# The last four groups' attention sums moved from TensorE to VectorE in a recommendation tower on one core

## The chip, the core and the metric

The kernel runs on one core of a Trainium2 chip. A core has TensorE (matrix products), VectorE, ScalarE, GpSimd and SyncE, each with its own instruction stream, and 16 DMA engines that they share. The metric is the device time of one execution in microseconds; lower is better.

## What is computed

For each of 512 samples, 50 table rows of 300 numbers are gathered. Two attentions score each row, a softmax over the 50 rows gives weights, and each attention sums the 50 rows by its weights. The two sums give h (300 numbers); f6 is a product of h; f7 multiplies all 44,850 products of two elements of h by a matrix w7. A final vector of 300 is multiplied with 200 label vectors of each sample, and a small tower of three layers follows. Cut to what matters:

```python
e = stack([tbl_n[ids[:, n]] for n in range(50)], axis=1)            # 512 x 50 x 300
score = exp((x @ w_a + b_a) @ w_b)                                   # two attentions, a mask left out here
q1 = einsum('bne,bn->be', x, softmax(score, axis=1))                 # and q2
h = concatenate([q1, q2], axis=1) @ w5 + b5
f6 = h @ w6 + b6
cross = h[:, iu] * h[:, ju] * g
f7 = cross @ w7 + b7
out8 = concatenate([f6, f7], axis=1) @ w8 + b8
z = einsum('bu,bku->bk', out8, label_embedding)                      # 512 x 200 x 300 labels, 123 MB
y = relu(relu(concatenate([z, dense_ctx], axis=1) @ W1 + b1) @ W2 + b2) @ W3
```

## The kernel before

**The attention.** The samples go in 8 groups of 64. A group's gather puts sample b's rows on two partitions, b and 64+b, with 25 rows ("features") each, so that a group is 25 tiles of 128x300 in the 60-slot buffer `stream`, in 5 batches of 5 features. Per feature VectorE makes two scores (`score`, L708, two multiply-and-add-up instructions) and ScalarE a sum of absolute values for the mask (`abs_sums`, L855). After the last feature VectorE takes the maximum (`maximum`, L714 to L728), ScalarE the softmax's exponentials (`softmax`, L872), and then, batch by batch, VectorE spreads the weights of 5 features over a 128x640 matrix `st` (`weights`, L740), against which TensorE multiplies the five gathered tiles (`sum_batch`, L1081, five products of 128x301, two records each in the trace). The product adds up the features and the two halves of a sample at once. `denominator` (L745), `take_q` (L880), `transpose_q` (L1094), `take_qT` (L888), and for every second group `h_products` (L1102) and `take_h` (L894) follow. Two groups give one block of 128 samples its h, which SyncE and ScalarE store to memory (`h_out` L544, L899) and SyncE loads back in shifted copies as factors (`first`, `second`).

**The sweep over w7.** The main loop has 284 "tiles": for one unit of w7 (750 KB) and one block of samples, VectorE multiplies factors into `cross` (`cross_tile`, L764, for the first 40 tiles also L767), and TensorE makes five products of 128x300 (`multiply`, L1123, ten records). Tiles 0 to 39 are one per unit, then two per unit (two blocks), tiles 238 to 283 again one per unit. `cross` has 5 buffers (CR), so VectorE is at most 5 tiles ahead; w7 has 5 (RAWS), and ScalarE scales a unit's tiles in place two units ahead (`scale`, L909). SyncE issues the loads in program order, each after the tile that frees its buffer.

**What sets the order.** Groups 0 and 1 run before the sweep. `place_attention` hangs every step of groups 2 to 7 on a tile number, for each engine: at tile x an engine does its tile and then the steps listed there, in the order in which they were placed. In the kernel before, one group takes 55 of the 1420 matrix products (11 tiles), and the last sum is at tile 70.

**Labels.** 80 chunks of 1500 KB. Eight are prefetched into buffers that the gathers and the early weights leave free (`PREFETCH`, `HOMES`); each later load waits until VectorE and others are done with the chunk 8 before (`label_load`, L565). 50 chunks are multiplied within the sweep (`LABELS_AT`, one every 3 tiles up to chunk 19), the others behind it.

The lines that end the waits which the prediction speaks of:

```python
        for step, j, b in SCALAR.get(x, ()):        # ScalarE: after tile x, in this order
...
        v, t = TILES[x]
        if t == VISITS[v][1] and v + LEAD < len(VISITS):
            scale(v + LEAD)
```

Of the kernel before, what the change touches and what calls it, by code (L numbers as in the profile page):

```python
# [13 lines left out]
P = 128  # L14
# [105 lines left out]


# [69 lines left out]
def place_attention():  # L191
# [52 lines left out]
    for b in range(NB):  # L244
        weighed(later(x, 10 + 6 * b), j, b)
    divided(later(x, 50), j)
# [8 lines left out]
def scaled(v):  # L255
# [9 lines left out]
SUMMED = {j: max(x for x, steps in TENSOR.items() if ("sum", j, NB - 1) in steps) for j in range(GROUPS - 3, GROUPS)}  # L265
PREFETCH = [(SUMMED[GROUPS - 3] + 2, GROUPS - 3), (SUMMED[GROUPS - 3] + 8, GROUPS - 3),
            (SUMMED[GROUPS - 2] + 2, GROUPS - 2), (SUMMED[GROUPS - 2] + 6, GROUPS - 2)]
PREFETCH += [(H_AT[BT - 1] + 6 + 4 * n, GROUPS - 1) for n in range(SBUFS - len(PREFETCH))]

HOMES = (7, 2, 3, 4, 5, 0, 1, 6)  # L270
# [35 lines left out]
def build(nc, a, out):  # L306

    with ExitStack() as ctx:
# [24 lines left out]
        st = early[:, 2 * EC * E:].rearrange("p (r m s b) -> p r m s b", r=STS, m=GN, s=2)  # L333
        spare = sb("spare", [P, LK * E])
# [27 lines left out]
        last = room[:, :].rearrange("p (k b) -> p k b", b=P)  # L362
        junk = room[:, 0:2 * E].rearrange("p (n e) -> p n e", n=2)
# [61 lines left out]
        s_ws = sem("batches_summed")  # L425
        s_rd = sem("rden_ready")
# [60 lines left out]
        def last_buffers(n, kind):  # L487
# [3 lines left out]
            return last[0:rows, at:at + len(ks), :], rows, ks  # L491

        @engines.sync
        def _(sp):
# [86 lines left out]
            for v in range(RAWS, len(VISITS)):  # L581
# [15 lines left out]
                while sent < SBUFS and PREFETCH[sent][0] <= now:  # L597

                    sp.wait_ge(s_ws, NB * (PREFETCH[sent][1] + 1))
                    if sent == SBUFS - 1:  # L600
                        sp.wait_ge(s_hx, BT)
                    label_load(sent)
# [24 lines left out]
        def _(pool):  # L627
# [6 lines left out]
            for j in range(GROUPS):  # L634
                for n in range(FP):
                    q, s, _ = batch(j, n // GN)
                    if n % GN == 0 and q >= BATCHES:

                        pool.wait_ge(s_ws, q - BATCHES + 1)
# [4 lines left out]
            def last_load(t):  # L644

                if t:
# [616 lines left out]
```

## Time and profile before

| | |
|---|---|
| median of 3 runs | 1083.8 us (1082.66 to 1085.82) |
| profiled execution | 1086.78 us, span 1084.6 us |
| TensorE busy | 921.0 us, 85% |
| VectorE busy | 711.8 us, 66% |
| ScalarE busy | 593.2 us, 55% |
| GpSimd busy | 323.1 us, 30% |
| moved by DMA | 331.32 MB, mean 305 GB/s |

The span is from the first to the last instruction of the profiled execution; 2.2 us of its time lie around it, and the execution is 3.0 us above the median of the runs. A busy share is a mean over stages that have different limits, so the stages are read apart.

### The profile page before, as it was taken

The numbers are of one execution on the slowest core, as the hardware profiler recorded it, in microseconds if no ns is written. First come the engines' busy times: TensorE is split into PE (matmuls) and PEld (weight loads), VectorE is DVE, ScalarE is ACT, GpSimd is POOL, SyncE is SP. The second block draws the span as 40 slices with busy tenths as digits, with TensorE's granted clock in tenths as the row PEclk, the third lists the DMA queues.
The fourth block names the chain that finished last, engine by engine and source line by source line (L and its number), as shares of the span: only waits on it lengthen the run. The fifth ranks groups of instructions, "written<-read, shape, count | busy, mean of one in ns | idle before, by whom it ended". The sixth has DMA issues, their size and how long they took to land.

```text
span 1084.6 us, 13339 instructions
## 1 busy us (share of the span) xinstructions
PE 921.0 (85%) x3698; PEld 681.0 (63%) x3698; DVE 711.8 (66%) x2644; ACT 593.2 (55%) x1629; POOL 323.1 (30%) x352
## 2 busy tenths in 40 slices
PE   1466889999999999999999999999999889894212
PEld 0245556677677777777777777777777666563212
DVE  4870997886876332339887833497777556679874
ACT  2632596969846423554444454634344577777543
POOL 7777747456530020020000001000002002324874
PEclk9688899999999999999999999999999999998555
DMA  8645988889676646978999995997999999998993
GB/s 253 225 116 134 333 323 267 297 316 323 212 235 213 244 133 200 358 243 334 382 381 386 379 342 179 289 379 311 375 345 354 394 411 409 410 387 338 426 424 159
DMA packets 91533, 331.32 MB, mean 305 GB/s; under 512 B 12258, under 2 KB 49324, under 8 KB 81220
## 3 DMA queue, kind: packets, MB, share of 16 engines
q1 hardware_dynamic: 78404, 296.86, 73.0%
q0 software_dynamic: 12288, 33.29, 10.4%
q8 instruction: 29, 0.48, 0.2%
q10 hardware_dynamic: 768, 0.34, 0.1%
q14 instruction: 44, 0.36, 0.1%
HBM read 329.45 MB, written 0.95 MB: 305 GB/s over the span
## 4 chain that ended last, share of the span: by engine, by line
PE 67%; DMA 13%; DVE 9%; POOL 5%; issue 3%; ACT 1%; SPq 0%; POOLq 0%; ACTq 0%; DVEq 0%
PE acc L1123 55%; PE xp L1081 8%; DMA stream<-in_lab 6%; DMA raw<-in_w 5%; POOL stream L640 5%; DVE room L708 4%; DVE stream L823 2%; DMA second<-h_rows 2%; PE xp L1102 1%; DVE cross L764 1%; PE xp L1182 1%; DVE cross L767 1%; DVE spare L823 1%; PE acc L1138 0%; PE xp L1172 0%
## 5 line engine op out<-in xcount | busy, mean ns | idle before, releaser
L1123 PE MATMUL acc<-raw,cross 128*128 128x300 f32 (+1 forms) x2840 | 738.3, 419 | 39.1 <-DVE cross L767 20.5
L1123 PEld LDWEIGHTS acc<-raw,cross 128*128 128x128 f32 (+1 forms) x2840 | 536.7, 191 | 227.1 <-DVE cross L767 28.0
L909 ACT ACTIVATE raw<-raw,g 128x300 f32<-128x300 f32 (+1 forms) x910 | 411.1, 532 | 252.9 <-DMA raw<-in_w 249.1
L764 DVE TENSOR_TENSOR cross<-first,second 128x640 f32<-128x640 f32 (+1 forms) x276 | 222.5, 825 | 201.1 <-PE acc L1123 123.4
L640 POOL DMA_INDIRECT stream<-in_pair,idx x200 | 204.9, 1025 | 105.2 <-issue 58.5
L823 DVE CUSTOM_DVE_ANT_0 stream<-stream,xp 128x300 f32<-128x300 f32 x487 | 192.1, 461 | 8.2 <-DMA stream<-in_lab 8.1
L708 DVE SCALAR_TENSOR_TENSOR room<-stream,wsc 128x300 f32<-128x300 f32 x400 | 165.2, 469 | 16.9 <-DMA stream<-in_pair,idx 16.9
L660 POOL DMA_DIRECT2D room<-h_rows x40 | 27.6, 1030 | 496.9 <-DVE cross L776 414.1
L1081 PE MATMUL xp<-stream,early 128*128 128x301 f32 x400 | 112.5, 432 | 11.2 <-DVE early L740 11.2
L855 ACT ACTIVATE xp<-stream 128x300 f32<-128x300 f32 x200 | 84.2, 421 | 44.2 <-DMA stream<-in_pair,idx 38.3
L1081 PEld LDWEIGHTS xp<-stream,early 128*128 128x128 f32 x400 | 78.7, 198 | 40.2 <-DVE early L740 13.2
L674 POOL TENSOR_TENSOR stream<-stream,o 128x300 f32<-128x300 f32 x63 | 55.5, 912 | 120.3 <-DMA stream<-in_lab 114.8
L740 DVE TENSOR_TENSOR early<-mask,room 128x640 f32<-128x640 f32 x40 | 32.7, 824 | 55.4 <-PE xp L1081 49.0
L823 DVE DVE_READ_ACCUMULATOR2_ANT z<- 128x1 f32 x695 | 56.7, 82 | 0.0
L1156 PE MATMUL xp<-ident,z 128*100 128x128 f32 x8 | 2.7, 333 | 56.4 <-ACT stream L964 42.8
L964 ACT ACTIVATE stream<-stream 128x300 f32<-128x300 f32 x63 | 27.6, 441 | 20.4 <-POOL stream L674 20.0
L1156 PEld LDWEIGHTS xp<-ident,z 128*100 128x100 f32 x8 | 1.1, 141 | 57.7 <-issue 43.5
L855 ACT ACTIVATION_READ_ACCUMULATOR xp<-stream 128x1 f32 x200 | 37.3, 186 | 0.0
L823 DVE CUSTOM_DVE_ANT_0 spare<-spare,xp 128x300 f32<-128x300 f32 x89 | 35.2, 461 | 2.1 <-DMA spare<-in_lab 1.9
L823 DVE CUSTOM_DVE_ANT_0 early<-early,xp 128x300 f32<-128x300 f32 x80 | 31.6, 460 | 0.8 <-DMA early<-in_lab 0.8
L708 DVE DVE_READ_ACCUMULATOR room<-stream,wsc 128x1 f32 x400 | 31.4, 78 | 0.0
L880 ACT ACTIVATE q_sb<-xp,rden 128x300 f32<-128x300 f32 x8 | 4.0, 505 | 42.5 <-DVE rden L745 42.5
(85 smaller groups left out, 313.4 us busy)
## 6 DMA issues: line engine op xcount, KB each, us to landing
raw<-in_w SPq DMA_DIRECT2D x190, 750.0 KB, 6.6
stream<-in_lab SPq DMA_DIRECT2D x55, 1500.0 KB, 9.9
spare<-in_lab SPq DMA_DIRECT2D x10, 1500.0 KB, 8.7
early<-in_lab SPq DMA_DIRECT2D x9, 1500.0 KB, 9.7
second<-h_rows SPq DMA_DIRECT2D x46, 256.0 KB
raw<-in_lab SPq DMA_DIRECT2D x4, 1500.0 KB, 25.7
second<-h_rows SPq DMA_DIRECT2D x46, 128.0 KB
stream<-in_pair,idx POOLq DMA_INDIRECT x200, 4.4
```

The source lines that it names most:

```text
L640: pool.indirect_dma_start(stream[:, slot(j, n), 0:E], None, a[f"pair_{n}"], bass.IndirectOffsetOnAxis(idx[:, j * FP + n:j * FP + n + 1], 0))\
L660: pool.dma_start(to[:, m, :], src).then_inc(s_last, 16)
L674: ins = pool.tensor_tensor(sl, sl, o8[:, t % 2, :], ALU.mult)
L708: dve.scalar_tensor_tensor(junk[:, a2, :], stream[:, slot(j, n), 0:E], 1.0, wsc[:, a2, 0:E], ALU.mult, ALU.mult, accum_out=sa[:, j % 2, a2 ...
L740: dve.tensor_tensor(st[:, q % STS, :, :, :], left, right, ALU.mult).then_inc(s_st, 1)
L764: ins = dve.tensor_tensor(cross[:, x % CR, 0:n, :], first[:, t, DG * s:DG * s + n, :], other.unsqueeze(1).broadcast_to([P, n, P]), ALU.mult)
L823: ins = dve.tensor_tensor_reduce(sl, sl, o8p, 1.0, 0.0, ALU.mult, ALU.add, z[:, t % 2, at:at + 1])
L855: act.activation(ajunk, stream[:, slot(j, n), 0:E], ACT.Abs, accum_out=absum[:, j % 2, n:n + 1])\
L909: act.activation(tile, tile, ACT.Copy, scale=g[0:rows_of(u, k), DG * u + k:DG * u + k + 1])\
L964: ins = act.activation(sl, sl, ACT.Copy, accum_out=z[:, t % 2, at:at + 1])
L1081: ins = pe.matmul(xp[:, j % 2, 0:E + 1], st[:, q % STS, n, :, :].rearrange("p s b -> p (s b)"), stream[:, slot(j, GN * b + n), 0:E + 1], s ...
L1123: ins = pe.matmul(acc[:, t, 0:E], cross[0:rows, x % CR, k, :], raw[0:rows, v % RAWS, k * E:(k + 1) * E], start=False, stop=x == DONE[t] an ...
```

## The change

For groups 4 to 7 (BY_VECTOR = 4) the weights are no longer spread and TensorE no longer multiplies the gathered tiles. Instead VectorE multiplies each gathered tile by the sample's weight, which is one number per partition, and adds it to a sum `qa` of 128x301, for 25 features and two attentions: 50 instructions a group, where the first two only multiply. Each instruction waits by semaphore for the one two before it, which wrote the same sum. TensorE then adds the two halves of the samples with two products against the 128x64 mask (`sum_halves`). `qa` lies where the spread weights lay. Group 4 keeps 11 tiles for its scores; the scores of groups 5, 6 and 7 are spread over 25 tiles each, one feature per tile, with the adds of the group before laid between them. The last sum is now at tile 118 or 119 instead of 70, and h of the last two blocks at tiles 84 and 124 instead of 54 and 76. Gathers, label prefetches and the first label wait accordingly: prefetches stand at tiles 79, 104, 108, 112, 120, 124, 128 and 130 (before: 51, 57, 62, 66, 82, 86, 90, 94), and chunk 0 is used at tile 119 instead of 103, chunk 19 at 176 instead of 160. From chunk 20 on (tile 185) all positions are as before. The factors of the last two units of the first block go to another buffer, `spare`, since `room` is still in use.

```diff
+BY_VECTOR = 4
+
+
+def adds(j, n=FP):
+
+    return 2 * (FP * (j - BY_VECTOR) + n)
...
+    def added(x, count, j):
+
+        for n in range(FP):
+            vector(later(x, n * count // FP), "add", j, n)
+        end = later(x, count)
+        tensor(later(end, 2), "halves", j, 0)
+        return end
...
     for j in range(AHEAD, GROUPS):
+        size = 9 if j < 2 * AHEAD else 11 if j <= BY_VECTOR else 25
         for b in range(NB):
-            size = 9 if j < 2 * AHEAD else 11
...
+            if j > BY_VECTOR:
+                if b == 1:
+                    divided(later(added(place(half - size // 3), 11 * size // 3, j - 1), 6), j - 1)
+                continue
...
-    for b in range(NB):
-        weighed(later(x, 10 + 6 * b), j, b)
-    divided(later(x, 50), j)
+    divided(later(added(later(x, 8), 60, j), 6), j)
...
+PREFETCH = [(SUMMED[GROUPS - 3] + 2, GROUPS - 3), (SUMMED[GROUPS - 2] + 2, GROUPS - 2), (SUMMED[GROUPS - 2] + 6, GROUPS - 2),
+            (max(SUMMED[GROUPS - 2] + 10, DONE[0] + 2), GROUPS - 2)]
+PREFETCH += [(SUMMED[GROUPS - 1] + 2 + 4 * n, GROUPS - 1) for n in range(SBUFS - 5)] + [(H_AT[BT - 1] + 6, GROUPS - 1)]
...
+        if c == 0:
+
+            x = max(x, later(SUMMED[GROUPS - 1], 2))
...
+        qa = early[:, 2 * EC * E:2 * EC * E + 4 * (E + 1)].rearrange("p (r s e) -> p r s e", r=2, s=2)
...
+            def add(j, n):
+
+                if n == 0:
+                    dve.wait_ge(s_pr, j + 1)
+                    if j < BY_VECTOR + 2:
+
+                        dve.wait_ge(s_ws, NB * BY_VECTOR)
+                    else:
+                        dve.wait_ge(s_hv, j - 1 - BY_VECTOR)
+                for s in range(2):
+                    row, weight = stream[:, slot(j, n), 0:E + 1], pr[:, j % 2, s, n:n + 1]
+                    if n:
+
+                        dve.wait_ge(s_add, adds(j, n) + s - 1)
+                        dve.scalar_tensor_tensor(qa[:, j % 2, s, :], row, weight, qa[:, j % 2, s, :], ALU.mult, ALU.add)\
+                            .then_inc(s_add, 1)
+                    else:
+                        dve.tensor_scalar(qa[:, j % 2, s, :], row, weight, None, ALU.mult).then_inc(s_add, 1)
...
+            def sum_halves(j):
+
+                pe.wait_ge(s_add, adds(j + 1, 0))
+                pe.wait_ge(s_q, j - 1)
+                for s in range(2):
+                    ins = pe.matmul(xp[s * GB:(s + 1) * GB, j % 2, 0:E + 1], mask[:, :], qa[:, j % 2, s, :], start=True,
+                                    stop=True, skip_group_check=True)
+                ins.then_inc(s_hv, 1)
```

**TensorE, tiles 31 to 57** (L1123 and, after the change, L1191 are the sweep's products; L1102 and L1170 make h of the second block; L1081 is a batch sum, L1150 the halves, L1162 the transposes). Before:

```order
L1102 MATMUL xp<-qT,early 100x128 x18
L1123 MATMUL acc<-raw,cross 128x300 x10
L1081 MATMUL xp<-stream,early 128x301 x5
L1123 MATMUL acc<-raw,cross 128x300 x5
L1081 MATMUL xp<-stream,early 128x301 x5
```

After:

```order
L1170 MATMUL xp<-qT,early 100x128 x18
L1191 MATMUL acc<-raw,cross 128x300 x110
L1150 MATMUL xp<-early,mask 64x301 x2
L1191 MATMUL acc<-raw,cross 128x300 x15
L1162 MATMUL xp<-ident,q_sb 100x128 x3
```

The batch sums between the tiles are gone; 22 tiles follow one another, and the two products for the halves stand behind them.

**VectorE, tiles 34 to 36 of the same place** (`early` written from `room` are the spread weights; `early` written from `stream` are the new sums; `room` written from `stream` are scores). Before:

```order
L764 TENSOR_TENSOR cross<-first,second 128x512
L767 SCALAR_TENSOR_TENSOR cross<-first,g,second 128x128
L708 SCALAR_TENSOR_TENSOR room<-stream,wsc 128x300 x4
L740 TENSOR_TENSOR early<-mask,room 128x640
L764 TENSOR_TENSOR cross<-first,second 128x512
```

After:

```order
L822 SCALAR_TENSOR_TENSOR cross<-first,g,second 128x128
L741 SCALAR_TENSOR_TENSOR room<-stream,wsc 128x300 x2
L792 TENSOR_SCALAR early<-stream,room 128x301 x2
L819 TENSOR_TENSOR cross<-first,second 128x512
L822 SCALAR_TENSOR_TENSOR cross<-first,g,second 128x128
L741 SCALAR_TENSOR_TENSOR room<-stream,wsc 128x300 x2
L789 SCALAR_TENSOR_TENSOR early<-stream,room,early 128x301 x2
L819 TENSOR_TENSOR cross<-first,second 128x512
```

One 128x640 instruction for five features has become two 128x301 instructions for each feature, and the scores have thinned to one feature per tile.

**ScalarE, tiles 31 to 34** (`hT` is h of the second block, `raw` the scaling of w7, `xp,room` from `stream` the absolute sums, `room` from `nmax` the softmax of group 4). Before:

```order
L909 ACTIVATE raw<-raw,g 128x300 x4
L855 ACTIVATE xp,room<-stream 128x300 x5
L872 ACTIVATE room<-room,nmax 128x25 x2
L909 ACTIVATE raw<-raw,g 128x300 x4
L894 ACTIVATE hT<-xp,b 100x128 x3
```

After:

```order
L953 ACTIVATE hT<-xp,b 100x128 x3
L958 DMA h_rows<-hT 100x128
L959 DMA h_rows<-hT 64x128
L968 ACTIVATE raw<-raw,g 128x300 x4
L912 ACTIVATE xp,room<-stream 128x300 x5
L931 ACTIVATE room<-room,nmax 128x25 x2
```

The softmax of group 4 now stands behind h of the second block, one unit's scaling and five absolute sums.

## Rows read from the trace of the kernel before

**Rows 1.** The page's parts 1 and 2: busy time; TensorE's busy tenths in 40 slices

```profile
PE 921.0 (85%) x3698; PEld 681.0 (63%) x3698; DVE 711.8 (66%) x2644; ACT 593.2 (55%) x1629; POOL 323.1 (30%) x352
...
PE   1466889999999999999999999999999889894212
```

**Rows 2.** Three stretches: length, busy us per engine, clock, DMA share, GB/s

```profile
223.00:547.40 324.40, 322.28 (x1342) 243.20 (x1341) 199.95 (x671) 173.79 (x461) 66.92 (x70) 1.00 0.77 268
547.40:838.40 291.00, 290.37 (x1182) 218.33 (x1181) 198.39 (x695) 132.78 (x299) 13.73 (x20) 1.00 0.90 337
838.40:1084.60 246.20, 154.04 (x616) 112.69 (x614) 161.36 (x660) 155.44 (x465) 89.75 (x105) 0.81 0.93 373
```

**Rows 3.** The chain that ended last, by engine (the page's part 4)

```profile
PE 67%; DMA 13%; DVE 9%; POOL 5%; issue 3%; ACT 1%; SPq 0%; POOLq 0%; ACTq 0%; DVEq 0%
```

**Rows 4.** Pieces of that chain in order of time: start us, length us, what

```profile
236.56 3.93 PE xp L1102 x36
...
245.54 2.54 PE xp L1081 x10
248.08 2.52 PE acc L1123 x10
...
413.60 60.61 PE acc L1123 x240
```

**Rows 5.** TensorE in order of time: start us, length us, instruction

```profile
222.96 7.74 PE L1123 MATMUL acc<-raw,cross 128*128 128x300 f32 x30
```

**Rows 6.** VectorE in order of time; in brackets its idle time before

```profile
196.55 0.68 DVE L764 TENSOR_TENSOR cross<-first,second 128x512 f32<-128x512 f32 x1
197.15 0.34 DVE L767 SCALAR_TENSOR_TENSOR cross<-first,g,second 128x128 f32<-128x128 f32 x1
197.41 0.46 DVE L708 SCALAR_TENSOR_TENSOR room<-stream,wsc 128x300 f32<-128x300 f32 x1
...
197.80 0.46 DVE L708 SCALAR_TENSOR_TENSOR room<-stream,wsc 128x300 f32<-128x300 f32 x1
...
384.10 0.82 DVE L740 TENSOR_TENSOR early<-mask,room 128x640 f32<-128x640 f32 x1 [3.50 <-PE xp L1081]
384.85 2.29 DVE L764 TENSOR_TENSOR cross<-first,second 128x640 f32<-128x640 f32 x3
```

**Rows 7.** ScalarE in order of time, around h of the second block

```profile
235.94 0.51 ACT L872 ACTIVATE room<-room,nmax 128x25 f32<-128x25 f32 x2
...
240.53 0.88 ACT L894 ACTIVATE hT<-xp,b 100x128 f32<-100x128 f32 x3 [2.33 <-PE xp L1102]
...
242.33 1.85 ACT L909 ACTIVATE raw<-raw,g 128x300 f32<-128x300 f32 x4 [0.91 <-ACT hT L894]
244.09 0.40 ACT L855 ACTIVATE xp<-stream 128x300 f32<-128x300 f32 x1
...
246.83 3.58 ACT L909 ACTIVATE raw<-raw,g 128x300 f32<-128x300 f32 x8
```

**Rows 8.** ScalarE, and below it VectorE, at the softmax of group 7

```profile
363.54 0.49 ACT L888 ACTIVATE qT<-xp 100x384 f32<-100x384 f32 x1 [5.01 <-PE xp L1094]
363.93 0.51 ACT L872 ACTIVATE room<-room,nmax 128x25 f32<-128x25 f32 x2
...
364.47 0.82 DVE L740 TENSOR_TENSOR early<-mask,room 128x640 f32<-128x640 f32 x1 [5.21 <-ACT room L872]
```

**Rows 9.** DMA issues: KB each, median us from issue to landing

```profile
raw<-in_w SPq DMA_DIRECT2D x190, 750.0 KB, 6.6
stream<-in_lab SPq DMA_DIRECT2D x55, 1500.0 KB, 9.9
...
raw<-in_lab SPq DMA_DIRECT2D x4, 1500.0 KB, 25.7
```

**Rows 10.** SyncE's queue behind h of the second block

```profile
244.94 0.94 SPq L548 DMA_DIRECT2D first<-h_rows  x2
...
249.47 0.36 SPq L512 DMA_DIRECT2D raw<-in_w  x1
```

More of the change, by code:

```diff
@@ L262 @@
 H_AT = {t: min(x for x, steps in TENSOR.items() if ("h", t, 0) in steps) for t in range(1, BT)}
[L265 to L270, printed above, removed]
+SUMMED = {j: max(x for x, steps in VECTOR.items() if ("add", j, FP - 1) in steps) for j in range(GROUPS - 3, GROUPS)}
+PREFETCH = [(SUMMED[GROUPS - 3] + 2, GROUPS - 3), (SUMMED[GROUPS - 2] + 2, GROUPS - 2), (SUMMED[GROUPS - 2] + 6, GROUPS - 2),
+            (max(SUMMED[GROUPS - 2] + 10, DONE[0] + 2), GROUPS - 2)]
+PREFETCH += [(SUMMED[GROUPS - 1] + 2 + 4 * n, GROUPS - 1) for n in range(SBUFS - 5)] + [(H_AT[BT - 1] + 6, GROUPS - 1)]
+HOMES = (2, 3, 4, 7, 5, 0, 1, 6)
 LABELS_AT = {}
@@ L425, in build @@
         s_ws = sem("batches_summed")
+        s_add = sem("vector_sum_steps")
+        s_hv = sem("halves_summed")
         s_rd = sem("rden_ready")
@@ L485, in h_rows_from, with last_buffers @@
             return bass.AP(h_rows.tensor, row * B + t * P, [[step * B, n] for step, n in dims] + [[1, P]])
-        def last_buffers(n, kind):
+        def last_buffers(t, n, kind):
             ks = [k for k, (a, _) in enumerate(LAST[n]) if a == kind]
             at, rows = sum(len(LAST[m]) for m in range(n)) + ks[0], rows_of(WN + n, ks[0])
-            return last[0:rows, at:at + len(ks), :], rows, ks
+            return (last if t else last_ahead)[0:rows, at:at + len(ks), :], rows, ks
         @engines.sync
@@ L597, in _ @@
                 while sent < SBUFS and PREFETCH[sent][0] <= now:
-                    sp.wait_ge(s_ws, NB * (PREFETCH[sent][1] + 1))
+                    sp.wait_ge(s_add, adds(PREFETCH[sent][1] + 1, 0))
                     if sent == SBUFS - 1:
                         sp.wait_ge(s_hx, BT)
+                    if HOMES[sent] == SBUFS - 1:
+                        sp.wait_ge(s_cr, DONE[0] + 1)
                     label_load(sent)
@@ L636, in _ @@
                     q, s, _ = batch(j, n // GN)
-                    if n % GN == 0 and q >= BATCHES:
+                    before, mine = divmod(q - BATCHES, NB)
+                    if n % GN == 0 and before >= BY_VECTOR:
+                        pool.wait_ge(s_add, adds(before, GN * (mine + 1)))
+                    elif n % GN == 0 and before >= 0:
                         pool.wait_ge(s_ws, q - BATCHES + 1)
@@ L644, in last_load @@
             def last_load(t):
-                if t:
+                if t == 1:
+                    pool.wait_ge(s_add, adds(GROUPS, 0))
+                if t > 1:
                     pool.wait_ge(s_cr, DONE[t - 1] + 1)
@@ L652, in last_load @@
                     for kind in range(2):
-                        to, rows, ks = last_buffers(n, kind)
+                        to, rows, ks = last_buffers(t, n, kind)
                         for m, k in enumerate(ks):
@@ L740, in weights @@
                 dve.tensor_tensor(st[:, q % STS, :, :, :], left, right, ALU.mult).then_inc(s_st, 1)
+            def add(j, n):
[13 more added lines that the diff above has]
+                        dve.tensor_scalar(qa[:, j % 2, s, :], row, weight, None, ALU.mult).then_inc(s_add, 1)
             def denominator(j):
-                dve.wait_ge(s_ws, NB * (j + 1))
+                if j < BY_VECTOR:
+                    dve.wait_ge(s_ws, NB * (j + 1))
+                else:
+                    dve.wait_ge(s_hv, j + 1 - BY_VECTOR)
                 dve.reciprocal(rden[:, j % 2:j % 2 + 1], xp[:, j % 2, E:E + 1]).then_inc(s_rd, 1)
@@ L773, in cross_tile @@
                 for kind in range(2):
-                    others, rows, ks = last_buffers(u - WN, kind)
+                    others, rows, ks = last_buffers(t, u - WN, kind)
                     by = second[0:rows, f % SR, kind, 0:P].unsqueeze(1).broadcast_to([rows, len(ks), P])
@@ L835, in _ @@
                         weights(j, b)
+                    elif step == "add":
+                        add(j, b)
                     else:
@@ L867, in softmax @@
                 act.wait_ge(s_mx, j + 1)
-                if j >= 2:
+                if j >= BY_VECTOR + 2:
+                    act.wait_ge(s_add, adds(j - 1, 0))
+                elif j >= 2:
                     act.wait_ge(s_st, NB * (j - 1))
@@ L1197, in _ @@
                         sum_batch(j, b)
+                    elif step == "halves":
+                        sum_halves(j)
                     elif step == "transpose":
```

2 lines of the change are left out of this document (1 added, 1 removed).

## Prediction

> **What bounds the kernel now.** I read the busy table first: TensorE is busy 85% of the span, and its line of tenths is a row of nines from slice 8 to about slice 31 [rows 1]. The chain of waits says the same of the end: 67% of it is TensorE [rows 3]. Then I asked for three stretches by themselves [rows 2]. From 223 to 547 us TensorE is busy 322.28 of 324.40 us at a granted clock of 1.00, VectorE 199.95 and the DMA engines 77%: there the time is TensorE's, and what leaves TensorE shortens the kernel. From 547 to 838 it is TensorE still, with the DMA at 90%. From 838 on TensorE works only 154 of 246 us, the DMA 93%: that stretch is loads. The reader should keep the third in mind, since work saved early can only reach the end if the loads come earlier too.
>
> The change acts within the first of these stretches. Tile 28 of the sweep starts at 222.96 us [rows 5]; counting ten records per tile from there, tile 128 starts at 547.4 us. Up to tile 28 and from tile 128 on the order is the same but for the labels, so I cost tiles 28 to 127 and then ask what happens to the loads.
>
> **What it removes from TensorE.** A batch of sums takes 2.54 us between the tiles, and a tile 2.52 (60.61 us for 24 tiles, 2.525 each) [rows 4]. Groups 4 to 7 have 20 batches: 20 x 2.54 = 50.8 us. What comes in is 8 products of 128x301 with 64 columns of mask; no row shows that shape, and the nearest is one of the five products of a batch, 2.54 / 5 = 0.51 us, so 4.1 us (from below: nothing, if they were free). The idle time of the stretch, 324.4 - 322.3 = 2.1 us, I take out here too and put back as waits below. TensorE's own need is then 324.4 - 50.8 + 4.1 - 2.1 = 275.6 us, 48.8 us less than before. h of the last block moves from tile 76 to 124, still inside.
>
> **What VectorE gets.** 200 adds of 128x301. None is in the trace. Their price, from start to start: a score reads two tensors of 300 columns and is followed by the next after 0.39 us, its accumulator read included (197.41 to 197.80). The instruction at L767 has the same operands as an add (two tensors and a number per partition) at 128 columns and takes 0.26 us to the next start; 512 columns take 0.60 and 640 columns 0.75 (384.10 to 384.85), so 1.2 ns a column, and 173 more columns give 0.46 us [rows 6]. From below, a score without the accumulator read of 0.08 is 0.31. From above, if an add started only when the one before had ended, it would cost L767's whole 0.34 plus 0.20 = 0.54 us. I take 0.44: it is nearest to L767, but the score at the same width is cheaper. The wait for the add two before costs nothing at that pace, since two starts are 0.88 us apart and an add lasts about 0.54; the scores wait in the same way. The 20 spread-weight instructions that go (0.75 us each) are 15 us of VectorE, off the path.
>
> The Trainium skill (VectorE: DVE Perf Modes, "The DRAIN you can't avoid") holds that a VectorE instruction does not start until the pipe of the one before is empty, and its formula for fp32 `tensor_tensor`, (N + 151) / 0.96 ns, gives an estimate of 0.47 us for 301 columns; by that the time below would be about 4 us longer. The trace speaks against the strict form: a score starts 0.07 us before the one ahead has ended [rows 6].
>
> **Does VectorE hide it?** The adds of groups 4, 5 and 6 stand in 19 tiles each. There VectorE has 19 tiles x 0.75 = 14.3, one feature of scores per tile, 19 x 0.78 = 14.8, and 50 x 0.44 = 22.0: 51.1 us against TensorE's 19 x 2.525 = 48.0. It is 3.1 us too slow per group, and 3.8 in group 4, whose first six tiles cost 0.60 + 0.26 = 0.86. In group 6 TensorE also makes h, 3.93 us [rows 4], which covers it; in group 7 (13 tiles, no scores) it is 9.8 + 22.0 = 31.8 against 32.8, covered. Sum: 6.9 us, if VectorE begins each run of adds without a lead.
>
> It does, because of ScalarE. The first add waits for the softmax, and the softmax stands in ScalarE's order behind a step that waits for TensorE. The kernel before shows this wait at group 7: the transposed q comes, then the softmax, and VectorE has stood 5.21 us [rows 8]. It cost little there, with several tiles made ahead. Now only the next tile is made ahead. Group 4: after TensorE's h, ScalarE copies it out and is free 1.84 us later (240.49, the end of h, to 242.33), scales four tiles (1.76), sums five absolute rows (244.09 to 246.83, 2.74) and makes the softmax (0.51): 6.9 us [rows 4, 7]. VectorE then has one feature of adds, 0.88, and the tile, 0.86: 8.6 us, against two tiles of TensorE, 5.05. TensorE waits 3.6 us. Group 5: q transposed 0.49 [rows 8], five tiles scaled 2.2, the absolute sums 2.74, softmax 0.51, add and tile 1.6 to 2.4: about 2.9 us late. Group 6 has h behind it, group 7 neither scaling nor sums in front. Sum: 6.5 us.
>
> **What SyncE and the DMA add.** With the sums gone, tiles 33 to 39 need a unit of w7 every 2.5 us, while SyncE is held by the factors of the second block for 4.5 us (244.94 to 249.47) [rows 10]. Before, tiles there took twice as long. ScalarE's slack of two units hides part, and TensorE is waiting then anyway: I take 1.5 us (0 to 5). At tile 130 five label loads are issued in a row, 7.7 MB, 20.6 us at 373 GB/s [rows 2]. That a load waits behind those ahead of it is seen where four label loads followed each other: 25.7 us to landing against 9.9 [rows 9]. The next w7 load, 5 us later, would land 15.6 + 6.6 = 22 us after its issue; it has four units, 20.2 us, less 0.5 for scaling. I take 3 us (0 to 8).
>
> **The sum.** 275.6 + 6.9 + 6.5 + 1.5 + 3.0 = 293.5 us instead of 324.4: 30.9 us less. Of the profiled execution's 1086.8 us that leaves 1055.9; the median of the runs is 3.0 below it, so 1052.9, say 1053. From tile 185 on labels and w7 are issued at the same tiles as before, so I expect the rest to move forward unchanged.
>
> **Rivals.** *VectorE hides everything* (0.13): adds at 0.31 us make no excess, and if ScalarE runs ahead enough there is no wait either. The time is then 1083.8 - 48.8 = 1035 to about 1045. For it: VectorE is busy only 62% in this stretch. Against it: the adds are packed into 70 of the 100 tiles.
>
> *Adds do not overlap* (0.13): at 0.54 us the excess is 8.8, 8.1, 4.2 and 4.0 = 25.1 us instead of 6.9; 1071. For it: each add depends on one just before it. Against: the scores' pace.
>
> *Loads take part of it back* (0.15): at tile 128 the kernel before has issued 16 label chunks, the changed one 7, so 13.8 MB more remain. The two later stretches moved 337 x 291.0 + 373 x 246.2 us = 189.9 MB [rows 2]; 203.7 MB at 373 GB/s take 546 us instead of 537. Without the 3 us of the five loads that is 1059, and up to 1068 if w7 waits behind labels more than once. For it: 373 is what the loads alone reached. Against: that stretch holds a drained end, so the engines can do more.
>
> *Slower* (0.04): the adds cost so much that VectorE becomes the bound for all 70 tiles. The four excesses are together 200 x price - 82.9 us; they eat the gain at 0.60 us, and at 0.65 the time is 1093. Nothing on VectorE at this width takes that, but an add that reads what was written two instructions ago is in no row.
>
> *No change* (0.03): the last stretch waits for loads whose start did not move. Against it: they are issued by tiles.
>
> **How the numbers follow.** The forecast, 1045 to 1060, has 0.52. The range must leave out no more than 0.2: from 1040 (half of the first rival below it) to 1073, above which lie the slower and unchanged cases and a tail of the second. A change of 0.3%, 3 us, is about what can be told from none: faster 0.93, same 0.03, slower 0.04.
>
> **What would show it.** Right: no L1081 after tile 27, tiles at 2.52 us between the runs of adds, adds 0.44 us apart, VectorE's idle time at the first add of groups 4 and 5 ended by the softmax, TensorE's waits on `cross` about 13 us in tiles 33 to 77, the stretch from tile 28 to 128 near 293 us, the rest unchanged at 537. Wrong: adds 0.5 us apart or more, TensorE waiting on `cross` through all the runs of adds, or w7 waits of ScalarE and idle TensorE from tile 130 on.

## The result and the profile after

The changed kernel takes 1067.5 us (median of 4 runs, 1066.5 to 1069.3) against 1084.1 us (median of 4, 1082.7 to 1085.8): a ratio of 0.984 [0.983, 0.986], 16.6 us faster. The forecast was 1053; the time lies in its range, and about half of the forecast gain came.

The page of the changed kernel, busy time, TensorE's and the DMA's lines of 40 slices, and the chain that ended last:

```profile
PE 884.4 (83%) x3514; PEld 648.8 (61%) x3514; DVE 780.1 (73%) x2824; ACT 593.0 (56%) x1629; POOL 319.0 (30%) x352
...
PE   0575989998999999999979998999999888984212
...
DMA  8645988899756757578999999888989999997993
...
PE 49%; DMA 19%; DVE 18%; issue 5%; ACT 4%; POOL 4%; SPq 0%; ACTq 0%; POOLq 0%; DVEq 0%
```

Against [rows 1, 3], TensorE lost 36.6 us of busy time and VectorE gained 68.3. In the chain of waits TensorE fell from 67% to 49%, while VectorE doubled to 18% and DMA rose from 13% to 19%. So TensorE no longer bounds nearly all of the time: VectorE and the DMA engines now hold parts of the chain. The windows say where: the first three answer to [rows 2], the last two split the second at tile 185 (674.1 us).

```profile
218.00:507.90 289.90, 279.79 (x1157) 207.06 (x1156) 247.81 (x738) 173.72 (x462) 64.48 (x71) 0.99 0.73 248
507.90:816.00 308.10, 296.56 (x1181) 221.77 (x1180) 218.22 (x808) 132.54 (x298) 13.73 (x20) 0.98 0.96 366
816.00:1065.00 249.00, 155.09 (x616) 113.81 (x614) 161.57 (x660) 155.63 (x465) 89.85 (x105) 0.80 0.92 370
507.90:674.10 166.20, 154.66 (x589) 114.34 (x588) 105.97 (x389) 68.80 (x152) 6.87 (x10) 0.96 1.01 385
674.10:816.00 141.90, 141.90 (x594) 107.43 (x593) 112.25 (x422) 63.75 (x146) 6.86 (x10) 1.00 0.91 345
```

The same stretch from tile 128 to 185 in the kernel before:

```profile
547.40:695.60 148.20, 148.20 (x589) 111.05 (x588) 84.51 (x266) 68.97 (x152) 6.87 (x10) 1.00 0.89 329
```

Tiles 28 to 127 take 289.9 us instead of 324.4: 34.5 us gained. Tiles 128 to 184 take 166.2 instead of 148.2: 18.0 us given back, in a stretch where the change moved no matrix product. The DMA engines stand at 1.01 there, before at 0.89, and moved 166.2 x 385 = 64.0 MB instead of 148.2 x 329 = 48.8. TensorE was idle for 11.5 of the 18.0 us and worked 6.5 us longer, at a granted clock of 0.96.

The table carries the whole time: us of TensorE between the starts of tiles, found by counting ten records of the sweep's products per tile. Columns e1 to e10 are the experiments below. Tile 28 started at 218.0 to 223.0 us in the twelve profiles, though the program up to it is the same, but for two softmaxes that e4 and e7 to e10 move on ScalarE; differences in that row I do not ascribe to any edit, and 5.0 of the 19.6 us between the two profiled spans are of that kind.

| tiles | before | after | e1 | e2 | e3 | e4 | e5 | e6 | e7 | e8 | e9 | e10 |
|---|---|---|---|---|---|---|---|---|---|---|---|---|
| up to 28 | 223.0 | 218.0 | 220.3 | 219.7 | 221.4 | 221.0 | 222.7 | 219.9 | 219.6 | 220.4 | 222.2 | 219.6 |
| 28–127 | 324.4 | 289.9 | 290.2 | 289.2 | 323.7 | 282.6 | 288.8 | 289.7 | 282.7 | 282.5 | 282.6 | 282.7 |
| 128–139 | 30.3 | 37.6 | 30.3 | 30.3 | 32.3 | 37.6 | 30.3 | 37.6 | 30.3 | 30.3 | 30.6 | 30.3 |
| 140–184 | 117.9 | 128.6 | 133.1 | 119.1 | 128.3 | 127.4 | 119.4 | 128.5 | 118.7 | 119.3 | 127.4 | 134.0 |
| 185–191 | 18.5 | 17.7 | 18.5 | 27.7 | 17.6 | 18.4 | 27.0 | 17.7 | 25.4 | 18.5 | 20.7 | 18.6 |
| 192–237 | 124.3 | 124.2 | 124.3 | 132.9 | 124.3 | 124.3 | 124.3 | 124.2 | 124.3 | 130.4 | 124.3 | 124.3 |
| 238–282 | 141.9 | 143.3 | 142.3 | 145.6 | 141.2 | 143.6 | 143.8 | 144.9 | 143.2 | 143.2 | 142.9 | 143.2 |
| 283–end | 104.3 | 105.7 | 105.6 | 105.9 | 104.4 | 105.7 | 105.7 | 104.8 | 105.3 | 105.6 | 105.2 | 105.7 |

**The adds.** VectorE in order of time in the changed kernel, at four adds (L789) between a score and the next tile:

```profile
246.30 0.47 DVE L741 SCALAR_TENSOR_TENSOR room<-stream,wsc 128x300 f32<-128x300 f32 x1
246.69 0.08 DVE L741 DVE_READ_ACCUMULATOR room<-stream,wsc 128x1 f32 x1
246.69 1.86 DVE L789 SCALAR_TENSOR_TENSOR early<-stream,room,early 128x301 f32<-128x301 f32 x4
248.46 0.69 DVE L819 TENSOR_TENSOR cross<-first,second 128x512 f32<-128x512 f32 x1
```

From 246.69 to 248.46 are 1.77 us for four, 0.44 each, and no add waited for the one two before it. (The group of all 192 has a mean duration of 0.533 us; the starts are closer than that, since the next begins before the one ahead has ended.) The Trainium skill (VectorE: DVE Perf Modes, "The DRAIN you can't avoid") says that the next instruction does not start until the pipe is empty, and adds that one which is not held starts earlier. The trace agrees with the second: starts 0.44 us apart at a duration of 0.53.

**Behind tile 128.** SyncE's queue in the changed kernel from 512 us; the columns are start, length of the issue, instruction:

```profile
513.63 0.56 SPq L591 DMA_DIRECT2D early<-in_lab  x1
514.24 1.39 SPq L591 DMA_DIRECT2D stream<-in_lab  x3
515.67 0.45 SPq L591 DMA_DIRECT2D spare<-in_lab  x1
...
518.24 5.38 SPq L538 DMA_DIRECT2D raw<-in_w  x2
...
528.71 8.21 SPq L538 DMA_DIRECT2D raw<-in_w  x1
...
553.25 0.33 SPq L538 DMA_DIRECT2D raw<-in_w  x1
```

The five label loads stand there in a row, as the prediction had them. (A row with x2 or x3 joins issues; between two w7 loads its length holds the time in which SyncE waits for a tile to end.) Three things follow. The issue of one w7 load holds SyncE for 8.21 us, where it takes 0.33 later. The w7 loads land late: from issue to landing in the kernel before (540 to 680 us) and in the changed kernel (500 to 670 us),

```profile
DMA to landing us min/median/max: 4.0/5.7/7.7
...
DMA to landing us min/median/max: 4.6/11.5/26.5
```

And ScalarE waits for w7. The waits of tiles 128 to 184, summed over the stretch, with their number and the longest; the first line is of the kernel before, the others of the changed kernel:

```profile
ACT raw L909 <- DMA raw<-in_w: 75.8, 24, 5.4
...
ACT raw L968 <- DMA raw<-in_w: 97.4, 24, 19.0
DVE cross L819 <- DMA second<-h_rows: 36.8, 5, 16.0
...
PE acc L1191 <- ACT raw L968: 7.1, 1, 7.1
...
PE acc L1210 <- ACT qT L1012: 3.7, 1, 3.7
```

ScalarE waits for w7 in both kernels; what is new is the long waits. TensorE in order of time at the first of its two stops (9.8 us late at tiles 139 and 140):

```profile
519.82 18.60 PE L1191 MATMUL acc<-raw,cross 128*128 128x300 f32 x73
545.49 19.85 PE L1191 MATMUL acc<-raw,cross 128*128 128x300 f32 x68 [7.08 <-ACT raw L968]
```

The second stop is at tiles 182 to 185 (7.4 us late). There ScalarE waits 6.51 us for a w7 load, and the copy for which TensorE stands 3.70 us comes behind the scaling of that load:

```profile
663.98 2.28 ACT L968 ACTIVATE raw<-raw,g 128x300 f32<-128x300 f32 x5 [6.51 <-DMA raw<-in_w]
666.17 0.47 ACT L1012 ACTIVATE qT<-xp 100x384 f32<-100x384 f32 x1
```

VectorE waits for a factor, `second`, at both stops (16.0 us until 542.99, 14.6 until 662.22), but goes on 2.5 and 4.5 us before TensorE does. The wait that ends last at both stops is one for w7; none of them is for the labels themselves.

### The profile page after: what moved, and what is told of

The parts are those of the page before. It is cut to its first block, busy times and chain, and to the rows that moved or that the text cites. A ratio compares the mean times of both kernels' runs of the same rounds, so it can differ in the third digit from the quotient of the medians.

```text
span 1065.0 us, 13152 instructions
## 1 busy us (share of the span) xinstructions
PE 884.4 (83%) x3514; PEld 648.8 (61%) x3514; DVE 780.1 (73%) x2824; ACT 593.0 (56%) x1629; POOL 319.0 (30%) x352
## 4 chain that ended last, share of the span: by engine, by line
PE 49%; DMA 19%; DVE 18%; issue 5%; ACT 4%; POOL 4%; SPq 0%; ACTq 0%; POOLq 0%; DVEq 0%
PE acc L1191 40%; DMA raw<-in_w 10%; DVE early L789 6%; DMA stream<-in_lab 6%; DVE room L741 5%; PE xp L1140 4%; POOL stream L672 4%; DVE cross L819 3%; ACT raw L968 2%; DVE stream L878 2%; ACT xp L912 2%; DMA second<-h_rows 2%; PE xp L1170 1%; PE xp L1250 1%; PE acc L1210 1%
## 5 line engine op out<-in xcount | busy, mean ns | idle before, releaser
L1191 PE MATMUL acc<-raw,cross 128*128 128x300 f32 (+1 forms) x2840 | 745.8, 423 | 51.9 <-ACT raw L968 23.4
L1191 PEld LDWEIGHTS acc<-raw,cross 128*128 128x128 f32 (+1 forms) x2840 | 541.7, 193 | 245.9 <-DVE cross L822 30.9
L672 POOL DMA_INDIRECT stream<-in_pair,idx x200 | 200.7, 1003 | 144.8 <-DVE early L789 65.8
L878 DVE CUSTOM_DVE_ANT_0 stream<-stream,xp 128x300 f32<-128x300 f32 x496 | 195.9, 463 | 8.7 <-DMA stream<-in_lab 8.3
L741 DVE SCALAR_TENSOR_TENSOR room<-stream,wsc 128x300 f32<-128x300 f32 x400 | 168.1, 472 | 13.8 <-DMA stream<-in_pair,idx 13.8
L695 POOL DMA_DIRECT2D room<-h_rows x30 | 20.6, 1003 | 439.1 <-DVE cross L831 315.9
L789 DVE SCALAR_TENSOR_TENSOR early<-stream,room,early 128x301 f32<-128x301 f32 x192 | 91.4, 533 | 0.0
L1140 PE MATMUL xp<-stream,early 128*128 128x301 f32 x200 | 56.7, 439 | 10.0 <-DVE early L773 10.0
L1140 PEld LDWEIGHTS xp<-stream,early 128*128 128x128 f32 x200 | 39.9, 201 | 25.4 <-DVE early L773 11.6
L1023 ACT ACTIVATE stream<-stream 128x300 f32<-128x300 f32 x64 | 28.1, 441 | 20.7 <-POOL stream L707 20.4
L878 DVE CUSTOM_DVE_ANT_0 spare<-spare,xp 128x300 f32<-128x300 f32 x80 | 31.7, 464 | 0.8 <-DMA spare<-in_lab 0.8
L773 DVE TENSOR_TENSOR early<-mask,room 128x640 f32<-128x640 f32 x20 | 16.3, 822 | 15.7 <-PE xp L1140 15.1
## 6 DMA issues: line engine op xcount, KB each, us to landing
spare<-in_lab SPq DMA_DIRECT2D x9, 1500.0 KB, 12.4
early<-in_lab SPq DMA_DIRECT2D x9, 1500.0 KB, 13.8
```

Source lines behind the costliest of these rows:

```text
L672: pool.indirect_dma_start(stream[:, slot(j, n), 0:E], None, a[f"pair_{n}"], bass.IndirectOffsetOnAxis(idx[:, j * FP + n:j * FP + n + 1], 0))\
L695: pool.dma_start(to[:, m, :], src).then_inc(s_last, 16)
L741: dve.scalar_tensor_tensor(junk[:, a2, :], stream[:, slot(j, n), 0:E], 1.0, wsc[:, a2, 0:E], ALU.mult, ALU.mult, accum_out=sa[:, j % 2, a2 ...
L789: dve.scalar_tensor_tensor(qa[:, j % 2, s, :], row, weight, qa[:, j % 2, s, :], ALU.mult, ALU.add)\
L878: ins = dve.tensor_tensor_reduce(sl, sl, o8p, 1.0, 0.0, ALU.mult, ALU.add, z[:, t % 2, at:at + 1])
L1023: ins = act.activation(sl, sl, ACT.Copy, accum_out=z[:, t % 2, at:at + 1])
```

## Experiments

**The theories.** Why is tile 185 reached 18.0 us later than tile 128 allows? *Theory A*: the order. Five label loads in a row hold up the w7 load behind them; spreading them out cures it. *Theory B*: the bytes. Because labels begin later, more has to be moved between tiles 128 and 185 than the engines can move; spreading changes nothing, and only moving bytes out of the stretch does. *Theory C*: the tower's weights ("top weights"), which SyncE loads at the second stop, are to blame for it. Beside that, for the stretch before 128: whether the softmax's place in ScalarE's order costs what was forecast. The recorded expectations use the letters in ways of their own; Theory C in e1 to e3 is a further rival, that VectorE's new work is what TensorE waits for there. Ratios are to the kernel before on the same chip.

**e1: one label load per turn.** At most one label load goes out after each unit of w7 (a turn of the loop, two tiles here), so no five stand in a row.

```diff
-                while sent >= SBUFS and sent - SBUFS in LABEL_X and sent < MORE + SBUFS \
+                if sent >= SBUFS and sent - SBUFS in LABEL_X and sent < MORE + SBUFS \
```

> The changed kernel, but SyncE issues at most one label load of chunk 8 and later per turn of its loop (one turn is one unit of w7), so that chunks 7 to 11 no longer go out in a row at tile 130. The changed kernel stands at 1067.5 us, with TensorE 9.8 us late at tiles 137 to 143 and 7.4 us at tiles 182 to 185. Theory A (the five loads in a row hold up w7 behind them): the 9.8 us shrink to under 4, time 1058 to 1063. Theory B (the DMA engines are short of bytes per second from tile 119 on, however the loads are ordered): the wait only moves to later tiles, time 1065 to 1069. Theory C (VectorE's new work is what TensorE waits for there): no change, 1066 to 1069, waits at the same tiles.

Measured: 1068.5 us, 0.985 [0.983, 0.987], as the changed kernel. Tiles 128 to 139 are back at 30.3 us, and tiles 140 to 184 went from 128.6 to 133.1: most of the wait moved on. The windows from tile 128 to 185:

```profile
510.50:673.90 163.40, 152.48 (x589) 112.09 (x588) 104.02 (x379) 66.46 (x147) 6.88 (x10) 0.98 1.01 386
```

The same rate, 386 GB/s, and 63.1 MB. Spread out, the loads cost 2.8 us less in this stretch (163.4 instead of 166.2) and nothing less in the whole. Theory A falls.

**e2: a pace for the label loads.** Each label load waits 10 tiles longer (`later` counts matrix products, five to a tile).

```diff
-                        and later(LABEL_X[sent - SBUFS], 8) <= now:
+                        and later(LABEL_X[sent - SBUFS], 58 if sent < 2 * LC else 8) <= now:
```

> The changed kernel, but chunks 8 to 27 are loaded about 12 tiles after the chunk whose buffer they take was used, instead of 2, so that they go out one every three tiles from tile 131 on and never in a row. Theory A (the loads in a row): the wait at tiles 137 to 143 is gone, and the backlog that lasted to tile 185 with it, so part of the 7.4 us there as well; time 1051 to 1058. Theory B (bytes per second): the same bytes are due by tile 206, so what is saved at tile 140 comes back by tile 200; time 1063 to 1069. Theory C (VectorE): 1066 to 1069.

The edit delays chunks 8 to 39, not 8 to 27 as the expectation has it. Measured: 1073.5 us, 0.989 [0.987, 0.991], slower than the changed kernel. Yet tile 185 comes 149.4 us after tile 128, so the 18.0 us are gone there:

```profile
508.90:658.30 149.40, 148.41 (x589) 111.07 (x588) 104.60 (x379) 66.28 (x147) 6.87 (x10) 1.00 1.00 384
```

57.4 MB instead of 64.0 went through it. The bytes came due later: 9.2 us at tiles 185 to 191, and, when the pace ended and five chunks went out one behind the other (around tile 230), 8.6 at tiles 192 to 237 and more behind. The time lies above the ranges of all three theories; that bytes put off are due later is as Theory B has it, with a badly placed pace.

**e3: the kernel before with the late labels alone.** The attention stays on TensorE; prefetches stand at the changed kernel's tiles and chunk 0 is used at tile 119.

```diff
+PREFETCH = [(x, j) for x, (_, j) in zip((79, 104, 108, 112, 120, 124, 128, 130), PREFETCH)]
...
+        if c == 0:
+            x = max(x, 119)
```

> The kernel before, with the changed kernel's positions for the label prefetches (tiles 79 to 130) and for the first label (tile 119) and nothing else of the change: TensorE still sums, the attention still ends at tile 74. Theory A or B (the later labels cost the time behind tile 130): from 1084 up by about what the changed kernel lost there, 9.8 + 7.4 us less the 0.8 us of the first label's wait at tile 104: 1096 to 1103, with waits at tiles 137 to 143 and 182 to 185. Theory C (the loss belongs to VectorE's sums): 1082 to 1087.

Measured: 1094.8 us, 1.008 [1.006, 1.010], 9.4 us slower. Tiles 28 to 127 take 323.7 us, as before; tiles 128 to 184 take 160.6, 12.4 more than before:

```profile
545.10:705.70 160.60, 152.60 (x589) 112.73 (x588) 105.19 (x387) 68.72 (x152) 6.87 (x10) 0.98 1.01 390
```

The time lies 1.2 us below the range expected of late labels. With no work moved to VectorE, the late labels alone make 12.4 of the changed kernel's 18.0 us of give-back, at 62.6 MB; so VectorE's new work is not what causes them. What the other 5.6 are was not shown by a run. By the table 5.3 of them lie in tiles 128 to 139 (37.6 against 32.3); in the changed kernel the factors of the last block are loaded in this stretch too, and 64.0 - 62.6 = 1.4 MB fit that, for 3.6 us at 385 GB/s.

**e4: the softmax ahead of the next absolute sums.** The maximum and the softmax of a group are placed before the next group's five absolute sums, no longer behind them.

```diff
             end = place(m - 1)
+            if j > AHEAD and b == 0:
+                maximum(end, j - 1)
             scalar(end, "abs", j, b)
...
-            if b == 0:
-                maximum(end, j - 1)
```

> The changed kernel, but in ScalarE's order the softmax of a group stands ahead of the five absolute sums at the same tile, not behind them (2.7 us each time). Theory A (VectorE begins the adds late because of ScalarE's order, and the loss behind tile 130 is of its own): TensorE's waits at tiles 35, 36, 60 and 61, 9.4 us together in the changed kernel, shrink by 4 to 5.5; time 1062 to 1064. Theory B (from tile 130 on the loads set the pace): what is gained by tile 120 is lost again by tile 185; time 1066 to 1068. Theory C (VectorE is simply the bound through the runs of adds): waits move to the next tiles, 1066 to 1068.

Measured: 1063.7 us, 0.980 [0.978, 0.982], by the ratios 4 to 5 us faster than the changed kernel. Tiles 28 to 127 take 282.6 us instead of 289.9: 7.3 less. The waits of that stretch in the changed kernel:

```profile
DVE early L792 <- ACT room L931: 20.9, 3, 11.8
...
PE acc L1191 <- DVE cross L819: 5.0, 8, 2.3
...
PE acc L1191 <- DVE cross L822: 3.4, 1, 3.4
```

and in e4:

```profile
DVE early L792 <- ACT room L931: 13.1, 3, 9.4
...
PE acc L1191 <- DVE cross L819: 3.9, 11, 0.4
...
PE acc L1191 <- DVE cross L822: 1.3, 2, 0.7
```

VectorE's first add waits 7.8 us less for the softmax, and TensorE's two long waits for `cross` (3.4 and 2.3 us) are gone. From start to start, tiles 34, 35, 59 and 60 are together 8.5 us shorter, the tiles with adds behind them 3.0 longer, and tile 100, where TensorE had waited 1.6 us for a copy of ScalarE, 1.8 shorter.

Behind tile 128 the stretch takes 165.0 us, 1.2 less than in the changed kernel: the gain is kept. The form of Theory B in this expectation, that what is gained by tile 120 is lost again by tile 185, is wrong. The loads hang on tiles and not on the time, so a stretch that begins earlier has about the same bytes to move (165.0 us at 384 GB/s, 63.4 MB).

**e5: the pace for chunks 8 to 27 only.**

```diff
-                        and later(LABEL_X[sent - SBUFS], 8) <= now:
+                        and later(LABEL_X[sent - SBUFS], 58 if sent < 28 else 8) <= now:
```

> The changed kernel with chunks 8 to 27 loaded about 12 tiles after the use of the chunk before them, instead of 2. In the second experiment the same edit reached on to chunk 39, and when its pace ended five chunks went out in a row at tile 230 and TensorE stood at tiles 236 to 240; here it ends at chunk 27, where the labels themselves pause, so that no loads follow one another in a row. Theory A (it is the loads in a row that cost): about 16 us ahead of the changed kernel at tile 185 as there, some of it lost at tiles 185 to 188, the rest kept: 1053 to 1060. Theory B (bytes per second behind tile 119 set the end, in whatever order): the bytes put off are missing later and the end does not come earlier: 1064 to 1070.

Measured: 1061.6 us, 0.978 [0.976, 0.980]. The windows of tiles 128 to 184 and 185 to 191:

```profile
511.50:661.20 149.70, 148.38 (x588) 110.94 (x587) 104.63 (x379) 66.04 (x147) 6.87 (x10) 1.00 1.00 383
661.20:688.20 27.00, 20.72 (x71) 14.70 (x70) 20.90 (x84) 12.25 (x28) 0.00 (x0) 0.87 1.03 393
```

16.5 us less up to tile 185 and 9.3 more in the seven tiles behind it: a net gain of about 7, so that the time falls between the two expected ranges. The stretch after that had room (0.91 and 345 GB/s in the changed kernel), so what is put off beyond tile 192 costs nothing.

**e6: the top weights five tiles later.** They are loaded at tile 187 instead of 182.

```diff
-                if earlier < later(DONE[1], 1) <= now:
+                if earlier < later(DONE[1], 30) <= now:
```

> The changed kernel with the seven loads of the tower's weights issued at tile 187 instead of 182. In the changed kernel SyncE spends 12 us on issuing them (654.6 to 666.2 us) against 3.3 us in the kernel before, and the load of w7 behind them waits. Theory A (that held queue is the 7.4 us at tiles 182 to 185): the wait shrinks to under 3 us and stays away, 1060 to 1064. Theory B (the DMA engines are full and the wait is for bytes): TensorE waits there as long or a few tiles later, 1065 to 1070.

Measured: 1069.3 us, 0.985 [0.983, 0.988], no change; tiles 128 to 184 take 166.1 us. SyncE's queue there:

```profile
662.57 13.68 SPq L538 DMA_DIRECT2D raw<-in_w  x2
...
683.86 0.37 SPq L635 DMA_DIRECT2D first<-in_wt  x1
```

The first row joins two issues. They took 0.33 us each, and between them SyncE waited for TensorE's next tile. So here SyncE is not held by its issues, as the w7 loads between 655 and 677 us show (shortest, median and longest issue in ns, and the same of the time to landing in us):

```profile
L538 SPq DMA_DIRECT2D raw<-in_w x4: 328/328/328, 655.8 to 675.9; - x4
...
DMA to landing us min/median/max: 4.2/13.2/14.6
```

Still TensorE stands for 3.74 us at the same product as in the changed kernel. Theory C falls: without the top weights and with a queue that is not held the w7 loads still land late, and the DMA share over tiles 128 to 184 is 0.98.

**e7: e4 and e5 together.**

```diff
+            if j > AHEAD and b == 0:
+                maximum(end, j - 1)
             scalar(end, "abs", j, b)
...
-                        and later(LABEL_X[sent - SBUFS], 8) <= now:
+                        and later(LABEL_X[sent - SBUFS], 58 if sent < 28 else 8) <= now:
```

> The fourth and the fifth experiment together: the softmax ahead of the absolute sums on ScalarE, and chunks 8 to 27 paced. Theory A: both gains add, 4 us from the softmax and what the fifth gives: 1049 to 1057. Theory B (bytes per second): the order of the loads gives nothing and the softmax alone is left, 1062 to 1067.

Measured: 1054.0 us (1051.5 to 1059.2), 0.973 [0.970, 0.975]. The parts add: tiles 28 to 127 take 282.7 us as in e4, tiles 128 to 191 174.4 (e5: 176.7).

**e8: e4, e5 and e6 together.** To the edit of e7 comes that of e6:

```diff
-                if earlier < later(DONE[1], 1) <= now:
+                if earlier < later(DONE[1], 30) <= now:
```

> The fourth, fifth and sixth experiment together. Theory A: as the seventh, and 2 to 4 us less where SyncE is no longer held at tile 182: 1046 to 1055. Theory B: 1062 to 1067.

Measured: 1052.2 us (1050.2 to 1056.9), 0.970 [0.968, 0.973]: the lowest median, 32 us below the kernel before by its ratio (0.0298 x 1084), and its interval and the changed kernel's do not meet. That it beats e7 can't be told from these runs. With the top weights moved, tiles 185 to 191 are back at 18.5 us, and 6.1 us come back later, where TensorE's tower waits for those weights (2.71 us idle, then a granted clock of 0.50 from 679.06 to 682.46 us):

```profile
676.08 0.27 PE L1224 MATMUL xp<-ident,z 128*100 128x128 f32 x1
679.06 2.07 PE L1233 MATMUL xp<-first 16*128 16x128 f32 x8 [2.71 <-DMA bt<-in_bt]
```

**e9 and e10: gentler paces, with e4's order.** In e9 chunks 8 to 27 wait 5 tiles longer; in e10 the pace falls from 10 tiles at chunk 14 to none at chunk 26.

```diff
-                        and later(LABEL_X[sent - SBUFS], 8) <= now:
+                        and later(LABEL_X[sent - SBUFS], 33 if sent < 28 else 8) <= now:
```

```diff
-                        and later(LABEL_X[sent - SBUFS], 8) <= now:
+                        and later(LABEL_X[sent - SBUFS], max(8, 58 - 4 * max(0, sent - 14))) <= now:
```

> The seventh experiment with the pace half as long: chunks 8 to 27 loaded about 7 tiles after the use of the chunk before them instead of 12. The seventh is at 0.973 of the kernel before; it came to tile 185 with no more loss than the kernel before and then lost 6.9 us at tiles 185 to 192. Theory A (only loads in a row cost): the seven-tile pace still lets two or three chunks follow one another at tile 131, so some of the 9.8 us come back, and tile 192 is no better: 1054 to 1060. Theory B (bytes put off are missed at tile 185): the loads come earlier by a bit over two chunks, so less is lost at tiles 185 to 192: 1048 to 1053.

> The seventh experiment with a pace that falls from 12 tiles at chunk 14 to 2 at chunk 27, so that the loads catch up slowly before tile 185. Theory A: nothing goes out in a row, so the time is that of the seventh or a little better: 1050 to 1055. Theory B: the bytes are there at tile 185, the 6.9 us there shrink to under 3, and none is lost before: 1047 to 1051. If the DMA engines cannot move more than they do between tiles 150 and 180, the wait only moves there: 1054 to 1060.

Measured: e9 1058.7 us, 0.976 [0.974, 0.977]; e10 1060.5 us, 0.978 [0.977, 0.980]. The windows from tile 128 to 185, of e9:

```profile
504.80:662.80 158.00, 151.23 (x588) 111.55 (x587) 104.44 (x381) 66.49 (x147) 6.87 (x10) 0.99 1.00 385
```

and of e10:

```profile
502.30:666.60 164.30, 154.19 (x588) 113.76 (x587) 104.44 (x379) 66.81 (x148) 6.87 (x10) 0.96 1.01 385
```

e10 is slower than e7, e9 hardly to be told from it (their intervals just overlap). e10 lies just above the range of its third case, that the wait only moves. e9's time fits its Theory A, but its loads in a row cost 0.3 us at tiles 128 to 139, while tiles 140 to 184 take 8.7 us more than in e7: the wait lies where the bytes are due. Less delay moves less beyond tile 185: 60.8 and 63.3 MB go through, and the stretch takes that much longer. Put beside the others, this is the plainest evidence for Theory B: over the stretches of e1, e2, e3, e5, e9, e10 and the changed kernel the bytes run from 57.3 to 64.0 MB and the length from 149.4 to 166.2 us, while the DMA share stays at 1.00 to 1.01 and the rate at 383 to 390 GB/s. So the length is bytes by the rate of this mix of loads.

## Why the prediction was right, and where it was wrong

**TensorE's own need and the adds: right in the sum, the terms off by 1 to 3 us.** The terms but the five loads made 290.5 us for tiles 28 to 127; 289.9 were measured. Counted tile by tile above 2.525 us, the softmax's lag cost 9.4 us (forecast 6.5), VectorE's excess in the runs of adds 5.1 (6.9; in e4, without the lag, 8.1), SyncE nothing (1.5), and a copy of ScalarE at tile 100 1.8, which no term stood for. That leaves 273.6 of TensorE's own need (275.6), so the hit within 0.6 us is partly luck: the misses cancel. The add's price of 0.44 us is what the trace shows, so the rivals with adds at 0.31 and at 0.54 us are out, and so is the slower one at 0.60.

**The softmax's place: right in mechanism, too small in size.** At group 4 TensorE was to wait 3.6 us; tiles 34 and 35 took 6.1 and 4.2 us from start to start instead of 2.525 each, 5.2 late. At group 5, forecast 2.9, tiles 59 and 60 took 5.0 and 4.3, 4.2 late. The idle times, 3.4 and 2.3 us, were not larger than forecast, and TensorE's waits for `cross` were 8.4 us (5.0 + 3.4) where about 13 had been named as a sign. What the sum put at nothing is what comes behind a wait: the granted clock fell to half, and the products took about twice their time.

```profile
243.20:246.60 3.40, 3.08 (x6) 2.19 (x7) 3.40 (x13) 3.40 (x9) 0.00 (x0) 0.51 1.10 236
314.90:318.30 3.40, 3.40 (x7) 2.27 (x8) 3.40 (x13) 3.37 (x10) 0.00 (x0) 0.50 0.32 132
```

e4, which removes the cause, takes 8.5 us off these four tiles, of which VectorE's excess gives 3.0 back.

**What the loads add: this is the step that failed.** The prediction put 3 us (0 to 8) on the five label loads, reckoned the wait of one w7 load behind them, and named "the rest unchanged at 537" as a sign of being right. From tile 128 to the end the trace shows 308.1 + 249.0 = 557.1 us. Of the 20 us between them 18.0 lie in tiles 128 to 184. That the five loads stood in a row was not the cause, as e1 shows. The right question was how much has to be moved before tile 185: in the kernel before this stretch moved 48.8 MB, and the nine chunks not yet issued add 13.8. The 62.6 MB are 168 us at the 373 GB/s that the prediction used and 163 at the 385 that the stretch then reached, 14 to 20 more than 148.2. (e3 moved just those 62.6 MB, in 160.6 us.) The prediction made that sum over all of the rest, in which other stretches have room (a DMA share of 0.91 from 674.1 to 816.0 us in the changed kernel), and so got 9 us, in a rival with a chance of 0.15. That rival, "loads take part of it back", is what happened: 1059 to 1068, measured 1067.5. Its mechanism was right in the bytes and wrong in the place; the forecast of 1053 itself had no such term. In the profiled execution, 1055.9 us by the sum and 1067.0 measured, the part behind tile 128 cost 17 us more than forecast; 5.0 us less up to tile 28, for which no step stands, hide some of that.

**The rest: nearly unchanged.** Tiles 185 to 237 differ by 0.9 us, those behind them by 2.8.

**As the prediction said of itself**, w7 waits of ScalarE and idle TensorE from tile 130 on would show it wrong, and they came: TensorE was idle for 11.5 us in tiles 128 to 184 (before: for none), and ScalarE's w7 waits rose from 75.8 to 97.4 us, the longest from 5.4 to 19.0.

## What to carry to other kernels

Where a change frees time in one stage and delays loads into the next, add up the bytes that must land before each deadline and divide by the rate the engines hold when full, stretch by stretch; a mean over the whole remainder hides a short stretch that is over its limit. Here spreading the issues of such loads changed nothing in the whole time, while putting off what was due only later took 16.5 us off the stretch, of which 9.3 came back behind it. And when one engine takes over another's work in a tight row, look where the instruction that starts it stands in a third engine's order: moving the softmax ahead of five sums was worth 7 us in its stretch, 4 to 5 in the whole time.

## What the runs showed of the hardware

- **The DMA engines when full.** On this one core they moved 383 to 390 GB/s over 149 to 166 us at a busy share of 1.00 to 1.01, in seven kernels with different orders of loads. The Trainium skill (Perfetto Trace Analysis, "Roofline") says that a core's share of the memory's rate is 358 GB/s when both cores of a pair draw on it, and that one core alone can pull more but is bounded by its 16 DMA engines at about 435 in sum; the rates here lie between the two. They are means of a mix: at the same share the changed kernel moved 416 GB/s in one slice of the stretch and 338 in a later one. Why the later one is slower no run shows.

```profile
560.00:580.00 20.00, 20.00 (x81) 15.07 (x80) 16.64 (x62) 9.81 (x22) 0.00 (x0) 1.00 1.02 416
640.00:660.00 20.00, 19.24 (x79) 14.24 (x78) 2.60 (x5) 7.64 (x18) 6.87 (x10) 1.00 1.02 338
```

- **With the DMA full, loads land late, and now and then the issue is held too.** In the changed kernel w7 loads issued between 500 and 670 us landed after 11.5 us (median), where the DMA share was 1.01 over the stretch; in the kernel before, at 0.89, after 5.7. One w7 issue took 8.21 us instead of 0.33, and the issue of one of the top weights (`wt`) 4.81 instead of 0.51 in the kernel before; what stood behind them on SyncE was issued that much later. In e6 no issue was held at the second stop, and TensorE stood as long there. Over the whole execution the median time to landing of a w7 load is 7.3 us, before 6.6 [rows 9].
- **TensorE after a wait.** As behind the softmax's two waits, so behind the loads' two (0.50 from 543.60 to 550.40 us after the first): in the changed kernel, after 3.70 us of idle time, six small products took twice the time that they take in e5, where nothing had stopped TensorE. The six products and the window over them, changed kernel:

```profile
666.69 3.37 PE L1210 MATMUL acc<-w,qT 100*128 100x300 f32 x6 [3.70 <-ACT qT L1012]
```

```profile
666.69:670.00 3.31, 3.31 (x7) 2.33 (x8) 0.00 (x0) 2.29 (x5) 0.00 (x0) 0.50 0.97 239
```

and e5:

```profile
657.16 1.68 PE L1210 MATMUL acc<-w,qT 100*128 100x300 f32 x6
```

The granted clock is 0.50 there, 1.2 instead of 2.4 GHz. This is how a wait costs more than its idle time: 6.5 of the 18.0 us are longer work, not idle time.
